# A fused attention and expert block on eight cores: new order of loads and key copies, zeroing by tile, the last expert pair as two singles, new order on all engines

## The edit

- Loads: the weights `Ak` go ahead of the first tile of x; `Aq` moves to ScalarE's queue. The rotary table and `Bk` are issued ahead of the copies of keys A1, and the broadcast rows of B ahead of those of A2.
- `values` are zeroed a tile at a time, and `add_values` of A waits for its own tile alone.
- The last expert pair of the last tile becomes two products of 256 columns, in banks of their own.
- The order of the steps on TensorE, ScalarE, VectorE and GpSimd, and the banks of the work uses, are new throughout. On ScalarE the rounding of experts 0 and 1 moves from among the copies of A2's probabilities to ahead of A2's exponentials. The diff shows the first part of the lists and TensorE's end; what follows is of the same kind.

```diff
@@ -42,31 +42,31 @@
 
 
 WORK_USES = (
-    ("A_k", 0, 0), ("A_x_t", 0, 1), ("A_q", 0, 2), ("A_k", 1, 3), ("A_v", 0, 0),
-    ("A_v", 1, 1), ("A_x_t", 1, 2), ("A_q", 1, 2), ("A_k", 2, 3), ("A_pt0", 0, 0),
...
+    ("A_k", 0, 0), ("A_x_t", 0, 1), ("A_q", 0, 2), ("A_k", 1, 3), ("A_x_t", 1, 0),
+    ("A_v", 0, 1), ("A_q", 1, 2), ("A_v", 1, 3), ("A_pt0", 0, 0), ("A_pt1", 0, 1),
+    ("A_k", 2, 3), ("A_pt2", 0, 2), ("A_x_t", 2, 0), ("A_q", 2, 1), ("A_pt3", 0, 3),
+    ("A_r", 0, 2), ("A_att", 0, 0), ("A_pt0", 1, 3), ("A_o", 0, 1), ("A_pt1", 1, 2),
...
+    ("pair3", 1, 3), ("gates_t", 2, 1), ("gate", 3, 2), ("bias", 2, 0), ("pair0", 2, 1),
+    ("pair1", 2, 2), ("pair2", 2, 3), ("gates_t", 3, 0), ("pair3", 2, 1), ("bias", 3, 2),
+    ("pair0", 3, 3), ("pair1", 3, 0), ("pair2", 3, 1), ("half6", 3, 2), ("half7", 3, 3),
 )
 WORK_AT = {use[0:2]: n for n, use in enumerate(WORK_USES)}
 
@@ -81,6 +81,7 @@
 }
 for _pair in range(EXPERT_PAIRS):
     FREED_BY[f"pair{_pair}"] = ("moe", 9, 2 * _pair + 3)
+FREED_BY["half6"], FREED_BY["half7"] = ("moe", 9, 8), ("moe", 9, 9)
 for _tag in "AB":
     for _b, _engine in enumerate(COPIED_BY):
         FREED_BY[f"{_tag}_pt{_b}"] = (f"{_tag}_pt_{_engine}", COPIES[_engine], COPIED_BY[:_b + 1].count(_engine))
@@ -261,9 +262,8 @@
                 sp.wait_ge(sem["out"], t + 1)
...
                 sp.dma_start(out[t], y_out[t]).then_inc(sem["store"], 16)
 
+            load_weight("Ak")
             load_x(0)
-            load_weight("Ak")
-            load_weight("Aq")
             load_weight("Av")
             load_ctx(1)
             load_x(1)
@@ -274,12 +274,12 @@
             load_ctx(3)
             load_x(3)
             load_weight("Ao")
-            spread_keys("A", 1)
             sp.dma_start(rope[:], dram["rope"]).then_inc(sem["ld_rope"], 16)
             load_weight("Bk")
+            spread_keys("A", 1)
             load_weight("Bq")
+            load_rows(rows_B, "rows_B", "ld_rows_B")
             spread_keys("A", 2)
-            load_rows(rows_B, "rows_B", "ld_rows_B")
             load_weight("Bv")
             load_weight("Bo")
             sp.dma_start(gate_f[:], dram["gate_w"]).then_inc(sem["ld_gate"], 16)
@@ -481,6 +481,13 @@
                 split_products(take_work(f"pair{pair}", t)[:], list(zip(chunks(u_hi[t]), chunks(u_lo[t]))),
                                [(experts_hi[:, c, cut], experts_lo[:, c, cut]) for c in range(CHUNKS)]).then_inc(sem["e_mm"], 1)
 
+            def last_expert(e):
+                pe.wait_ge(sem["u_lo"], tiles)
+                bank = take_work(f"half{e}", tiles - 1)
+                cut = slice(e * EMBED, (e + 1) * EMBED)
+                split_products(bank[:, 0:EMBED], list(zip(chunks(u_hi[tiles - 1]), chunks(u_lo[tiles - 1]))),
+                               [(experts_hi[:, c, cut], experts_lo[:, c, cut]) for c in range(CHUNKS)]).then_inc(sem["e_mm"], 1)
+
             def transpose_gates(t):
                 pe.wait_ge(sem["gates"], t + 1)
                 pe.transpose(take_work("gates_t", t)[:, 0:P], gates[t][:], ident[:]).then_inc(sem["gates_tp"], 1)
...
@@ -498,175 +505,176 @@
             A_k(0)
             A_x_t(0)
             A_q(0)
+            A_k(1)
             seed("A", 0)
-            A_k(1)
             scores("A", 0, 0)
             scores("A", 0, 1)
+            A_x_t(1)
             A_v(0)
+            A_q(1)
             A_v(1)
-            A_x_t(1)
-            A_q(1)
-            A_k(2)
             transpose_probs("A", 0, 0)
             transpose_probs("A", 0, 1)
+            A_k(2)
             transpose_probs("A", 0, 2)
             seed("A", 1)
             scores("A", 1, 0)
             scores("A", 1, 1)
+            A_x_t(2)
+            A_q(2)
             transpose_probs("A", 0, 3)
             inverse_t("A", 0)
-            A_x_t(2)
...
+            project_o("B", 3)
+            expert_pair(0, 1)
             gate(2)
-            bias(1)
-            expert_pair(0, 1)
-            inverse_t("B", 3)
             expert_pair(1, 1)
-            project_o("B", 3)
+            expert_pair(2, 1)
+            u_t(3)
+            expert_pair(3, 1)
             transpose_gates(2)
-            expert_pair(2, 1)
+            gate(3)
             bias(2)
-            expert_pair(3, 1)
             expert_pair(0, 2)
-            u_t(3)
             expert_pair(1, 2)
-            gate(3)
             expert_pair(2, 2)
+            transpose_gates(3)
             expert_pair(3, 2)
-            transpose_gates(3)
+            bias(3)
             expert_pair(0, 3)
-            bias(3)
...
@@ -759,120 +767,121 @@
                 act.activation(gate_hi, gate_f[:], ACT.Copy).then_inc(sem["c_gate_hi"], 1)
 
             act.dma_start(ctx_t[:, 0], dram["ctxT"][0]).then_inc(sem["ld_c0"], 16)
+            act.dma_start(weight["Aq"][:], dram["Aq"]).then_inc(sem["ld_Aq"], 16)
             act.dma_start(cols[:], dram["cols"]).then_inc(sem["ld_cols"], 16)
             act.dma_start(mask_u8[:, 0], dram["mask"][:, 0]).then_inc(sem["ld_m0"], 16)
             x_copy(0)
             first_keys_high()
             queries("A", 0)
             keys_high("A", 1)
+            x_copy(1)
             exponentials("A", 0, 0)
             exponentials("A", 0, 1)
-            x_copy(1)
+            queries("A", 1)
+            tanh_of_gains()
             exponentials("A", 0, 2)
-            queries("A", 1)
             exponentials("A", 0, 3)
-            keys_high("A", 2)
-            tanh_of_gains()
             probs_copy("A", 0, 0)
             probs_copy("A", 0, 1)
             probs_copy("A", 0, 2)
-            inverse_copy("A", 0)
+            keys_high("A", 2)
             x_copy(2)
             exponentials("A", 1, 0)
+            queries("A", 2)
+            inverse_copy("A", 0)
             exponentials("A", 1, 1)
             exponentials("A", 1, 2)
-            queries("A", 2)
+            probs_copy("A", 1, 0)
             exponentials("A", 1, 3)
-            probs_copy("A", 1, 0)
+            keys_high("A", 3)
             probs_copy("A", 1, 1)
             probs_copy("A", 1, 2)
-            keys_high("A", 3)
-            x_copy(3)
+            expert_high(0)
+            expert_high(1)
+            exponentials("A", 2, 0)
+            inverse_copy("A", 1)
             rope_copy(0)
-            exponentials("A", 2, 0)
             exponentials("A", 2, 1)
             y_copy(0)
+            gate_high()
+            probs_copy("A", 2, 0)
+            expert_high(2)
             keys_high("B", 0)
+            exponentials("A", 2, 2)
+            x_copy(3)
             queries("B", 0)
-            inverse_copy("A", 1)
-            exponentials("A", 2, 2)
             exponentials("A", 2, 3)
             queries("A", 3)
-            probs_copy("A", 2, 0)
-            expert_high(0)
             probs_copy("A", 2, 1)
-            expert_high(1)
+            expert_high(3)
             probs_copy("A", 2, 2)
...
@@ -943,7 +952,8 @@
 
                 if t == 0:
                     dve.wait_ge(sem["ld_rows_" + tag], 16)
-                    dve.wait_ge(sem["c_values"], tiles)
+                if tag == "A":
+                    dve.wait_ge(sem["c_values"], t + 1)
                 dve.wait_ge(sem[tag + "_v_mm"], t + 1)
                 halves = values[t][:].rearrange("p (n two) (half d) -> p n (two half) d", two=2, d=HEAD_DIM)[:, :, 0:4:3, :]
...
             def expert_sum(e, t):
 
-                dve.wait_ge(sem["e_mm"], EXPERT_PAIRS * t + e // 2 + 1)
+                dve.wait_ge(sem["e_mm"], EXPERT_PAIRS * t + e // 2 + 1 + (e == EXPERTS - 1 and t == tiles - 1))
                 dve.wait_ge(sem["moe"], 9 * t + e + 1)
+                if t == tiles - 1 and e >= EXPERTS - 2:
+                    product = work_bank(f"half{e}", t)[:, 0:EMBED]
+                else:
+                    product = work_bank(f"pair{e // 2}", t)[:, (e % 2) * EMBED:(e % 2 + 1) * EMBED]
                 dve.scalar_tensor_tensor(
-                    out=moe[t][e % 2], in0=work_bank(f"pair{e // 2}", t)[:, (e % 2) * EMBED:(e % 2 + 1) * EMBED],
+                    out=moe[t][e % 2], in0=product,
                     scalar=gates[t][:, e:e + 1], in1=moe[t][1 - e % 2], op0=ALU.mult, op1=ALU.add).then_inc(sem["moe"], 1)
 
             def bias_sum(t):
...
-            def zero_values():
-                for t in range(tiles):
-                    dve.memset(values[t][:], 0.0).then_inc(sem["c_values"], 1)
+            def zero_values(t):
+                dve.memset(values[t][:], 0.0).then_inc(sem["c_values"], 1)
 
             def zero_masked(t):
                 dve.memset(k_masked[t][:].bitcast(F32), 0.0).then_inc(sem["c_masked"], 1)
 
+            zero_values(0)
             zero_masked(1)
-            zero_values()
             zero_masked(2)
             stats_x(0)
-            zero_masked(3)
+            zero_values(1)
+            first_keys()
             apply_x(0)
-            first_keys()
             bf16_constants()
+            stats_x(1)
```

(259 more changed lines are left out.)

196 lines of the change are left out of this document (79 added, 117 removed), and 6 rows, old and new, of the table WORK_USES.

## The program it belongs to

```python
# x, ctx: (32, 128, 256); 16 heads of 16; 8 experts, top 2
def cross(query, key, mask):                       # attention "A"
    q, k, v = heads(query @ Wq.T + bq), heads(key @ Wk.T + bk), heads(key @ Wv.T + bv)
    s = jnp.where(mask, -1e9, einsum('bhqd,bhkd->bhqk', q, k) / 4)
    return merge(softmax(s) @ v) @ Wo.T + bo

def ffn(x):                                        # attention "B", then experts
    r = rope(x)
    q, k, v = r @ Wq.T + bq, r @ Wk.T + bk, x @ Wv.T + bv
    x1 = layer_norm(x + causal_attention(q, k, v) @ out_proj_w.T + out_proj_b, ln1)
    gates = softmax(x1 @ gate_w.T + gate_b)        # the best two are kept, not renormalised
    moe = sum(top_gates * (x1 @ expert_w[top].T + expert_b[top]))
    return layer_norm(x1 + moe, ln2)

x = x + tanh(g_xattn) * cross(layernorm(x), ctx, mask)
x = x + tanh(g_ffn) * ffn(layernorm(x))
```

## The kernel as it stood

| | |
|---|---|
| time, median of 3 runs | 123.78 us (123.0 to 124.8) |
| the profiled execution: time / span of its slowest core (5) | 124.65 / 122.9 us |
| spans of the eight cores | 118.5 to 122.9 us |
| mean granted clock, cores 0 to 7 | 0.989, 0.982, 0.987, 0.992, 0.991, 0.965, 0.989, 0.976 |
| busy: TensorE, VectorE, ScalarE, GpSimd | 89%, 81%, 62%, 54% |
| DMA on the main queue | 9.07 MB, 26.2% of the 16 engines' span |
| half of the expert weights, issue to landing | 13.1 us |

### Profiler output for the unedited kernel

The page is one execution under the profiler, slowest core; times in us unless marked ns, Lnnn a source line. Parts: engine busy times, 40 slices in busy tenths (PEclk is TensorE's granted clock), DMA queues, the critical chain, the costliest instruction groups (busy, mean ns, idle before and its releaser), DMA issues. The chain is left out here.

```text
span 122.9 us, 3187 instructions; the slowest of 8 cores (118.5 to 122.9 us)
## 1 busy us (share of the span) xinstructions
PE 109.2 (89%) x1086; PEld 84.2 (68%) x1086; DVE 99.1 (81%) x268; ACT 76.1 (62%) x294; POOL 66.7 (54%) x119
## 2 busy tenths in 40 slices
PE   7989699999990999999998999999979999999800
PEld 2368497887780776867777788877867888878400
DVE  6864998989655353697899998989999898989882
ACT  2124899999996069899899899969961200120000
POOL 5068588668946028497699699887841201100120
PEclk9999999999998559999999999999999999999997
DMA  2998139899993000020000200200000010001002
GB/s 69 210 311 224 62 97 203 204 156 315 291 331 141 0 0 5 0 85 3 5 0 0 85 5 0 88 5 0 0 3 5 0 41 1 0 5 45 0 0 85
DMA packets 5328, 9.47 MB, mean 77 GB/s; under 512 B 952, under 2 KB 2624, under 8 KB 5056
## 3 DMA queue, kind: packets, MB, share of 16 engines
q1 hardware_dynamic: 4880, 9.07, 26.2%
q10 hardware_dynamic: 432, 0.20, 0.6%
HBM read 6.91 MB, written 0.52 MB: 60 GB/s over the span
## 5 line engine op out<-in xcount | busy, mean ns | idle before, releaser
L720 ACT ACTIVATE probs<-bank,neg_max_B 128x128 f32<-128x128 f32 x64 | 20.6, 403 | 0.6 <-DVE neg_max_B L980 0.5
L720 ACT ACTIVATE probs<-bank,neg_max_A 128x128 f32<-128x128 f32 x64 | 20.1, 416 | 1.0 <-DVE neg_max_A L980 1.0
L439 PE MATMUL bank<-ident,probs 128*128 128x128 f32 x128 | 19.0, 286 | 0.5 <-DVE scratch L974 0.4
L730 ACT ACTIVATE probs_t<-bank 128x512 f32<-128x512 f32 x24 | 14.0, 644 | 5.8 <-PE bank L439 5.8
L439 PEld LDWEIGHTS bank<-ident,probs 128*128 128x128 f32 x128 | 14.9, 146 | 3.1 <-issue 1.7
L1064 DVE SCALAR_TENSOR_TENSOR scratch<-bank,gates,scratch 128x256 f32<-128x256 f32 x32 | 15.3, 478 | 1.4
L1279 POOL TENSOR_TENSOR rstd<-var_eps,neg_half 128x1 f32<-128x1 f32 x8 | 4.6, 569 | 20.2 <-DVE var_eps L887 20.2
L321 PE MATMUL bank<-w_experts_hi,u_hi 128*128 128x512 f32 x32 | 14.0, 438 | 0.8 <-DVE scratch L1064 0.7
L1382 POOL TENSOR_TENSOR inv_sums<-probs 128x256 f32<-128x256 f32 x16 | 11.8, 737 | 4.8 <-ACT probs L720 4.3
L980 DVE TENSOR_REDUCE neg_max_B<-bank 128x4 f32<-128x512 f32 x16 | 10.7, 684 | 3.9 <-PE bank L430 3.9
L321 PE MATMUL bank<-w_experts_hi,u_lo 128*128 128x512 f32 x32 | 12.7, 396 | 0.0
(11 more groups left out here) (129 smaller groups left out, 259.8 us busy)
## 6 DMA issues: line engine op xcount, KB each, us to landing
w_experts_f<-in_experts SPq DMA_DIRECT2D x2, 1024.0 KB, 13.1
k_masked<-scratch SPq DMA_DIRECT2D x14, 128.0 KB, 2.1
rows_B<-in_rows_B SPq DMA_DIRECT2D x1, 772.0 KB, 7.6
x_in<-in_x SPq DMA_DIRECT2D x4, 128.0 KB, 5.8
out<-x_in SPq DMA_DIRECT2D x4, 128.0 KB, 1.7
ctx_t<-in_ctxT SPq DMA_DIRECT2D x3, 128.0 KB, 6.0
rows_A<-in_rows_A SPq DMA_DIRECT2D x1, 257.0 KB, 7.2
w_Ak<-in_Ak SPq DMA_DIRECT2D x1, 256.0 KB, 4.6
```

The lines of the kernel that those rows point to most:

```text
L439: done = pe.transpose(bank[:, i * P:(i + 1) * P], probs[prob_slot(tag, t)][:, b * GROUP + i, :], ident[:])
L720: done = act.activation(probs[prob_slot(tag, t)][:, n, :], score_banks[b][:, i * P:(i + 1) * P], ACT.Exp, bias=neg_max[tag][t][:, n:n + 1] ...
L730: act.activation(probs_t[prob_slot(tag, t)][:, b * GROUP:(b + 1) * GROUP, :].rearrange("p h q -> p (h q)"), work_bank(f"{tag}_pt{b}", t)[: ...
```

## Expected

TensorE was taken to bound the kernel from about 50 us and VectorE the tail, with gains only before 50 us. Terms -5.0 + 2.0 = -3.0 us took 123.8 to 120.8 us, range 118.2 to 124.6.

## Measured

The kernel now needs 9.5% more time.

The kernel after takes 135.82 us (median of 4 runs, 134.91 to 135.95) against 123.95 us for the kernel before: ratio 1.0945, 95% interval 1.085 to 1.1039. It is slower by about 12 us. Some executions of any kernel run with one die longer at a lower clock, as the profiled ones of the kernel before (dies at 119.7 and 121.1 us) and of the first experiment did; the ratios and their intervals leave such executions out, the medians do not.

What follows compares the result with a forecast made beforehand.

Steps and rivals of the forecast that it cites:

- Filling the idle transfers early removes TensorE's wait for the keys of B0 and the half clock behind it (-5 us).: Before 50 us: weights and keys land 4 to 5 us earlier, saving 3.0 us of wait and 2 us of half clock.
- ScalarE waits 1 to 2 us for the expert weights, and TensorE passes on 1.5 us.: At ScalarE's rounding of two experts, reached at 28.9 us; weights land at 29 to 31 us; cost about 1.5 us.
- The keys of A2 come later in ScalarE's order (+0.5 us).: In ScalarE's new order, keys of tile 2 come later, adding 0.5 us.
- The order of the middle moves work between banks but removes none of it.: Middle of the kernel: the new order removes no work; no gain or cost was booked for it.
- The two single experts give nothing (0 us).: In the tail, VectorE's last seven expert sums run 4.02 us without a gap, so splitting the last pair gains 0 us.
- The named way to the other side: Broadcast rows slow transfers, weights land near 36 us, ScalarE stands 6 us, clock drops: 127 us; slower in all 0.16.

Runs made afterwards that it cites:

- the first experiment: The kernel after with the first loads put back as before (x of tile 0, Ak, Aq, Av on the sync queue; columns second on ScalarE's): 133.37 us, ratio 1.0782.

## Afterwards

### Why the prediction was wrong

The forecast was 120.8 us and faster; the kernel took 135.8 us and was 9.5% slower. The main cause: ScalarE rounds the first two experts ahead of the exponentials of A2, and reaches that place before their weights have landed. It waits 2.8 to 4.1 us on every core, with all that follows behind it, and TensorE's clock falls. The sync queue issues these weights behind a wait for the keys of A2, too late for this early use. With the rounding moved behind those exponentials the kernel took 130.6 us, and with the rounding left and the first half of the weights issued ahead of the wait for the keys it took 130.1 us. Either gives back about 3.9 of the 9.5 points, 5 of the 12 us. Late low keys of B2 are a second cause (131.9 us with them earlier, 2.2 points), late first loads likely a third (133.4 us with them as before, 1.6 points, within the uncertainty), and a part stays open.

- **Filling the idle transfers early removes TensorE's wait for the keys of B0 and the half clock behind it (-5 us).** The mechanism was right, the size was not. With the earlier transfers alone, made to the kernel before, the weights landed about 4 us earlier (4 to 5 us were forecast), the wait (1.0 to 3.0 us before) was gone on all eight cores and the clock was full there; yet the ratio was 0.99 (0.9785 to 1.0014), about 1.2 us. The 5 us were those of core 5 of one execution: the other seven waited 1.0 to 2.4 us, and only one of them showed less than full clock from 40 to 45 us (0.66). One reading was off: the query weights do not move, they stand between the same two copies in both kernels. And in the whole change the gain never came, as everything around it was later.
- **ScalarE waits 1 to 2 us for the expert weights, and TensorE passes on 1.5 us.** This is the step that failed. The order of the two lists had been read rightly. ScalarE was to reach the rounding at 28.9 us and the weights, issued at 24.2 us, to land at 29 to 31 us, 5 to 7 us later. Measured on the eight cores: ScalarE there at 31.1 to 34.5 us, weights issued at 26.1 to 29.6 us, the first half landed 7.7 to 9.0 us after that. The two delays, of ScalarE and of the issue, are about equal and cancel; the time from issue to landing, put some 2.5 us too short, does not, and so the wait was 2.8 to 4.1 us. The estimate also contradicts the step before it: core 5 of the kernel before took 12.1 us from issue to landing, and landing 4 to 5 us earlier than that is 31.3 to 32.3 us. The price was missed by more: taking the wait away gave back 3.9 points, about 4.9 us, where 1.5 us were booked, because the clock fell behind it (means of 0.77 to 0.89 from 35 to 50 us, 1.00 without the wait) and nothing was booked for that.
- **The keys of A2 come later in ScalarE's order (+0.5 us).** On core 4 ScalarE started on them at 25.4 us, against 18.5 us on core 5 before. Most of that is the late start: the queue's wait for these keys ended 8.2 us after the first exponentials, 7.0 to 8.1 us before, so the order itself costs about 1 us. With the rounding moved away, A2's exponentials start 17.5 to 17.6 us after the first ones, against 17.0 us on average before, so +0.5 us was about right. The late keys do hold back the loads behind them in the queue, whose transfers stood idle from 26 to 28 us on core 4, but they do not explain ScalarE's wait: with the first loads put back the weights were issued at 25.0 to 26.2 us, and the wait was still 3.0 to 3.7 us, as ScalarE came earlier too.
- **The new place of the first loads had no term.** The weights Aq stand ahead of the columns on ScalarE's queue, Ak ahead of x of tile 0 on the other. A transfer of 5 KB, the columns, took 7.0 us on core 4 to land after its issue at 1.71 us (on core 5 before, 4.8 us after 1.23 us), and VectorE now makes the first keys, which need it, ahead of normalising x. TensorE waited 3.6 us on core 4 and was granted 0.57 of its clock from 10 to 15 us. With the first loads put back the kernel took 133.4 us, so the loads are worth some 2 us, which the interval (1.0606 to 1.0958) does not set apart from nothing. The Trainium skill, "DMA: Bandwidth & Descriptors", section "Issuing engines are not separate DMA queues", says that transfers started by different engines run on the same 16 DMA engines and interleave. By that rule Aq on the other queue brings no more bandwidth; the trace agrees so far as the share was 0.96 from 6 to 10 us with both queues in use, and Aq took 5.8 us to land there against 5.5 us before.
- **"The order of the middle moves work between banks but removes none of it."** True for the work, and yet the new order likely cost 2.2 points, about 2.7 us. VectorE makes the low keys of B2 behind two normalisations, TensorE waits 1.8 us for their copy, and the clock falls (0.79 from 85 to 95 us on core 4, 0.66 from 80 to 90 us on cores 1 and 2). With only that step moved ahead of the normalisations the kernel took 131.9 us (ratio 1.0729, 1.0548 to 1.091, which just overlaps the 1.085 to 1.1039 of the kernel after; all six times lie below its four), and the clock stayed at 1.00 from 70 to 90 us on every core.
- **The two single experts give nothing (0 us).** Nothing contradicts it: VectorE's last six sums run without a gap in 3.42 us both while and after the last product ends. It was not tried alone.
- **The named way to the other side** was expert weights that still land near 36 us, a 6 us stand of ScalarE and 127 us. They did land at 34.1 to 38.0 us and the stand came, at 2.8 to 4.1 us. The reason named, that the broadcast rows slow the transfers, did not: with the rows moved forward in the kernel before, the weights landed earlier. And the stand came on top of two other losses, with the clock behind each.

The clock is a part of each loss. TensorE's busy time on the slowest core grew by 4.1 us at equal work, and the four cores with the lowest mean clocks (0.921 to 0.943) are the longest, 131.3 to 134.2 us; the other four have 127.2 to 130.7 us at 0.957 to 0.978. The Trainium skill, "TensorE: Matmul & The Clock Gate", section "HAM oscillation — how this bites in real kernels", describes a wait for a DMA that lets the clock fall, so that the next matmuls start slow; the trace of core 4 agrees, with half the clock behind a wait of 1.8 us for a DMA, and a lower clock also behind waits of 3.6 and 3.0 us for other engines.

With all three causes removed at once the kernel took 125.7 us, ratio 1.0183 (1.0057 to 1.0308). The three alone gave 1.6, 3.9 and 2.2 points, 7.7 together, and at once 7.6, so within the intervals they add up. Open are the last 1.8 points, or more, if the earlier transfers give their 1% here too. In that run A2's exponentials still start at 31.6 to 32.8 us, against 29.3 to 30.6 us before, behind first exponentials at 14.1 to 15.2 us against 12.4 to 13.5 us; that VectorE's order of first keys and normalisation makes this is argued, not tried.

### What to carry to other kernels

When a queue holds waits among its loads, a load lands at the end of the last wait ahead of it, plus the time of the transfers still outstanding, plus its own; each of the three can move. With the wait ending as before and less data behind it, the weights landed about 4 us earlier; in the whole change a wait that ended 3 to 6 us later ate this up. Then set the landing against the time at which its user arrives in the same new order, since a late start moves both. A step that needs such a load must not stand in an in-order list ahead of steps that everything else feeds on. And the price of a wait depends on whether the clock falls behind it on the slowest core: here one of up to 2.1 us went with about 2.7 us of the time and one of 2.8 to 4.1 us with about 4.9 us, while waits of 1.0 to 3.0 us in the kernel before, with the clock falling behind two of eight, went with about 1.2 us.

### What was not expected

The same program loses its clock on some cores and not on others, though their waits differ by little. In the execution after, cores 1, 2, 4 and 7 waited 2.1, 1.6, 1.8 and 1.7 us for the keys of B2 and were granted 0.66 to 0.68 from 80 to 90 us. Cores 0, 3 and 6 waited 1.4, 1.2 and 1.6 us for them and were granted 1.00, as was core 5, which had no such wait over 0.7 us. The first four have spans of 131.3 to 134.2 us, the others 127.2 to 130.7 us. In the kernel before, the clock fell behind waits of 3.0 and 1.8 us for the keys of B0 (cores 5 and 7) but not behind 2.4 and 2.1 us (cores 6 and 2). Since the time is that of the slowest core, such a wait is priced by the unlucky core.
